# Two of a step's 32 exponential groups computed on VectorE, and a norm spread over three steps

### What is the reference?

```python
Q, K, V = X @ Wq + bq, X @ Wk + bk, X @ Wv + bv
scores = einsum('bhqd,bhkd->bhqk', q, k) / sqrt(16)
attn = softmax(scores, axis=-1)
out = einsum('bhqk,bhkd->bhqd', attn, v)
out = out.transpose(0, 3, 2, 1).reshape(b, s, 256)
x = layernorm(x + out @ Wo + bo)
gate = silu((x @ w_gate) * s_gate); up = (x @ w_up) * s_up
x = layernorm(x + ((gate * up) @ w_down) * s_down)
```

### Which lines change?

VectorE computes two groups in each step from step 2 on: the even group of tiles 3 and 9, or of 4 and 10 in the steps that also carry parts of a norm. It scales the scores to the bits of a float, splits exponent and fraction with two bitwise operations, and evaluates a polynomial in the fraction, in eight operations on 128x1024. Its coefficients are scaled so that the product with the exponent's bits is the exponential itself, up to the polynomial's error. The products with V of those groups come five places later in their step. A finished chunk's scaling and sums, its statistics and scaling, and its transposed parts now lie in three steps, around the polynomials. The buffers of exponentials are kept by group and no longer by tile. GpSimd's conversion of the down weights comes behind the last polynomial, and ScalarE's queue loads Wq ahead of its part of x.

```diff
--- before.py
+++ after.py
@@ -1,3 +1,4 @@
+import math
 import numpy as np
 import concourse.bass as bass
 from concourse import mybir
@@ -37,9 +38,20 @@
     HALF = 64
     VW = HD + 1
     NSLOT = 2
+    HALVES = 6
     SCALE = float(HD) ** -0.5
     SAFE = 40.0
     EPS = 1e-5
+
+    POLY = [0.497856220586085034, 0.355317066452090582, 0.105596708582285969, 0.0402255823502833695,
+            -0.000948847364620385358]
+    QUARTER = [p * 2.0 ** (2 * j - 1) for j, p in enumerate(POLY)]
+    TO_BITS = SCALE * math.log2(math.e) * 2 ** 23
+    LOWEST = -126.0 * 2 ** 23
+    FRACTION, FOURTH, EXPONENT, BIAS = 0x007FFFFF, 0x3E800000, 0x7F800000, 0x40000000
 
     with ExitStack() as ctx:
         arena_at = (nc.sbuf_base + 63) // 64 * 64
@@ -106,6 +118,10 @@
         r_tmp = place("r_tmp", [P, TPC, HID], f32, at_parts + 24 * KB)
         out_tmp = place("out_tmp", [P, TPC, HID], f32, at_parts + 28 * KB)
 
+        bits = place("bits", [P, 2, CW], i32, at_parts + 16 * KB)
+        mant = place("mant", [P, 2, CW], i32, at_parts + 20 * KB)
+        poly = [place(f"poly{i}", [P, 2, CW], f32, at_parts + 24 * KB + 4 * KB * i) for i in range(2)]
+
         at = region(32 * KB)
 
         qy = place("qy", [P, CH, KO, 2, CW], f32r, at)
@@ -129,7 +145,7 @@
         sg = place("sg", [P, 2, CW], f32, at + 4 * KB)
 
         at = region(33 * KB)
-        probs = place("probs", [P, 3, NQ, CW], f32, at)
+        probs = place("probs", [P, HALVES, 2, CW], f32, at)
         at32 = place("at32", [P, KO, VW, UW], f32, at + 24 * KB)
         attn_q = [place(f"attn_q{i}", [P, HD, UW], f32, at + 29 * KB + 2 * KB * i) for i in range(2)]
         xt_hi = place("xt_hi", [P, KO, S], f32r, at)
@@ -186,6 +202,11 @@
         q_loaded = [sem(f"q_loaded{i}") for i in range(NSLOT)]
         scores_ready = sem("scores_ready")
         exp_done = sem("exp_done")
+        poly_read = sem("poly_read")
+        poly_bits = sem("poly_bits")
+        poly_exponent = sem("poly_exponent")
+        poly_step = sem("poly_step")
+        poly_done = sem("poly_done")
         pv_done = sem("pv_done")
         attn_saved = sem("attn_saved")
         at_put = [sem(f"at_put{i}") for i in range(2)]
@@ -266,6 +287,33 @@
 
             return 16 * 2 * NQ * 2 if quad == 0 else 16 * (2 * NQ + 2)
 
+
+        def poly_tiles(s):
+
+            if s < 2:
+                return []
+            return [4, 10] if s > QUADS and s % QUADS else [3, 9]
+
+        def value_order(s):
+
+            behind = {3: 8, 4: 9, 9: 14, 10: 15}
+            late = {behind[kt]: kt for kt in poly_tiles(s)}
+            others = [kt for kt in range(UPS) if kt not in poly_tiles(s)]
+            return [late[i] if i in late else others.pop(0) for i in range(UPS)]
+
+        ORDER = [value_order(s) for s in range(STEPS)]
+        BY_POLY = [2 * (UPS * s + kt) for s in range(STEPS) for kt in poly_tiles(s)]
+        POLY_NO = {g: n for n, g in enumerate(BY_POLY)}
+        BY_ACT = [g for g in range(2 * UPS * STEPS) if g not in POLY_NO]
+        ACT_NO = {g: n for n, g in enumerate(BY_ACT)}
+
+        def products_of(g):
+
+            s, kt = g // 2 // UPS, g // 2 % UPS
+            return UPS * s + (kt if g % 2 else ORDER[s].index(kt)) + 1
+
         def part_of(c, k, part):
 
             if k < 2:
@@ -483,15 +531,15 @@
                                         ).then_inc(ln1_rstd, 1)
 
             pool.wait_ge(late_loaded, 16 * 3)
-            for c in range(LAST):
+            for c in range(LAST - 1):
                 ln1_power(c)
 
 
             pool.wait_ge(scores_ready, 2 * UPS * (STEPS - QUADS + 1))
             nc.gpsimd.tensor_copy(wg[:], gate8[:].bitcast(i8)).then_inc(ffn_w_ready, 1)
             nc.gpsimd.tensor_copy(wu[:], up8[:].bitcast(i8)).then_inc(ffn_w_ready, 1)
-            for quad in range(2, QUADS):
-                pool.wait_ge(k_loaded[quad], keys_of(quad))
+            ln1_power(LAST - 1)
+            pool.wait_ge(poly_done, len(BY_POLY))
             nc.gpsimd.tensor_copy(wd[:], down8[:].bitcast(i8)).then_inc(ffn_w_ready, 1)
 
             for c in range(LAST):
@@ -509,10 +557,10 @@
 
         @block.scalar
         def _(act):
+            act.dma_start(w_raw[:, 0, :].rearrange("p (k n) -> p k n", k=KO),
+                          Wq.rearrange("(k p) n -> p k n", p=P)).then_inc(w_loaded[0], 16)
             for d in range(2, CH):
                 act.dma_start(x_tok[UW * d:UW * (d + 1), 0:TPC, :], x_view[0, d]).then_inc(x_loaded[0], 16)
-            act.dma_start(w_raw[:, 0, :].rearrange("p (k n) -> p k n", k=KO),
-                          Wq.rearrange("(k p) n -> p k n", p=P)).then_inc(w_loaded[0], 16)
             act.dma_start(bq_c[:], bq.rearrange("(k p) -> p k", p=P),
                           allow_slow_non_contiguous=True).then_inc(bias_loaded, 16)
             act.dma_start(bk_c[:], bk.rearrange("(k p) -> p k", p=P),
@@ -554,16 +602,17 @@
 
 
             act.wait_ge(v_psum, TT // 2)
-            for g in range(2 * UPS * STEPS):
-                u, p = g // 2, g % 2
+            waited = 0
+            for n, g in enumerate(BY_ACT):
                 ring = g % 3
 
                 act.wait_ge(scores_ready, g + 1)
-                if p == 0 and u >= 3:
-
-                    act.wait_ge(pv_done, u - 2)
+                if n >= HALVES and products_of(BY_ACT[n - HALVES]) > waited:
+
+                    waited = products_of(BY_ACT[n - HALVES])
+                    act.wait_ge(pv_done, waited)
                 nc.scalar.activation(
-                    probs[:, u % 3, 2 * p:2 * p + 2, :].rearrange("p a b -> p (a b)"),
+                    probs[:, n % HALVES, :, :].rearrange("p a b -> p (a b)"),
                     ps[:, 2 * ring:2 * ring + 2, :].rearrange("p a b -> p (a b)"),
                     ACT.Exp, bias=0.0, scale=SCALE).then_inc(exp_done, 1)
 
@@ -756,19 +805,68 @@
                 nc.vector.tensor_tensor(qy[:, c, ko, 1, :], ps[:, bank, :], qy[:, c, ko, 0, :].bitcast(f32), ALU.subtract
                                         ).then_inc(yt_ready, 1)
 
+            def exponentials(n):
+
+                g = BY_POLY[n]
+                ring, res = g % 3, poly[n % 2]
+                mant_f, bits_f = mant.bitcast(f32), bits.bitcast(f32)
+                if n == 0:
+
+                    for quad in range(2, QUADS):
+                        dve.wait_ge(k_loaded[quad], keys_of(quad))
+                if n:
+                    dve.wait_ge(poly_done, n)
+                dve.wait_ge(scores_ready, g + 1)
+                nc.vector.tensor_scalar(bits[:], ps[:, 2 * ring:2 * ring + 2, :], TO_BITS, LOWEST, ALU.mult, ALU.max
+                                        ).then_inc(poly_read, 1)
+                dve.wait_ge(poly_read, n + 1)
+                nc.vector.tensor_scalar(mant[:], bits[:], FRACTION, FOURTH, ALU.bitwise_and, ALU.bitwise_or
+                                        ).then_inc(poly_bits, 1)
+                dve.wait_ge(poly_bits, n + 1)
+                nc.vector.tensor_scalar(bits[:], bits[:], EXPONENT, BIAS, ALU.bitwise_and, ALU.bitwise_xor
+                                        ).then_inc(poly_exponent, 1)
+                if n >= 2:
+
+                    dve.wait_ge(pv_done, products_of(BY_POLY[n - 2]))
+                nc.vector.scalar_tensor_tensor(res[:], mant_f[:], QUARTER[4], mant_f[:], ALU.add, ALU.mult
+                                               ).then_inc(poly_step, 1)
+                for i in (3, 2, 1):
+                    dve.wait_ge(poly_step, 4 * n + 4 - i)
+                    nc.vector.scalar_tensor_tensor(res[:], res[:], QUARTER[i], mant_f[:], ALU.add, ALU.mult
+                                                   ).then_inc(poly_step, 1)
+                dve.wait_ge(poly_exponent, n + 1)
+                dve.wait_ge(poly_step, 4 * n + 4)
+                nc.vector.scalar_tensor_tensor(res[:], res[:], QUARTER[0], bits_f[:], ALU.add, ALU.mult
+                                               ).then_inc(poly_done, 1)
+
             dve.wait_ge(bo_added, TT // 2)
             for s in range(STEPS):
-                save_attn(s)
                 c = s // QUADS - 1
-                if s >= QUADS and s % QUADS == 0:
+                if s:
+                    save_attn(s - 1)
+                tiles = [POLY_NO[2 * (UPS * s + kt)] for kt in poly_tiles(s)]
+
+                stage = s % QUADS if c >= 0 else 0
+                if stage == 1:
                     scale_attn(c)
+                if stage == 2:
+                    ln1_stats(c)
+                if stage == 3:
+                    ln1_parts(c, 0)
+                if tiles:
+                    exponentials(tiles[0])
+                if stage == 1:
                     ln1_add(c, 0)
+                if stage == 2:
+                    ln1_scale(c)
+                if stage == 3:
+                    ln1_parts(c, 1)
+                if tiles:
+                    exponentials(tiles[1])
+                if stage == 1:
                     ln1_add(c, 1)
-                    ln1_stats(c)
```

(38 more changed lines are left out.)

### What did one profiled run look like?

The page is one execution under the profiler, slowest core; times in us unless marked ns, Lnnn a source line. Parts: engine busy times, 40 slices in busy tenths (PEclk is TensorE's granted clock), DMA queues, the critical chain, the costliest instruction groups (busy, mean ns, idle before and its releaser), DMA issues.

```text
span 638.8 us, 9678 instructions
## 1 busy us (share of the span) xinstructions
PE 621.4 (97%) x3952; PEld 260.8 (41%) x3952; DVE 150.0 (23%) x284; ACT 531.6 (83%) x611; POOL 54.7 (9%) x51
## 2 busy tenths in 40 slices
PE   7997999999999999999999999999999999999985
PEld 6892222222222323222233222222323225978965
DVE  5672000000001201000012100001231003677784
ACT  3536999999999899999999999999899996353360
POOL 5606000000000000000000000000120000102011
PEclk9996999999999999999999999999999999999997
DMA  9666882211102010101110101112010000101102
GB/s 195 116 101 81 119 120 41 33 20 23 25 11 62 10 27 11 28 8 30 42 32 4 32 11 27 23 16 61 9 27 10 4 7 6 39 1 34 33 11 56
DMA packets 36180, 24.68 MB, mean 39 GB/s; under 512 B 24930, under 2 KB 30946, under 8 KB 35538
## 3 DMA queue, kind: packets, MB, share of 16 engines
q1 hardware_dynamic: 34644, 23.22, 21.6%
q10 hardware_dynamic: 1488, 0.79, 0.5%
HBM read 6.56 MB, written 4.33 MB: 17 GB/s over the span
## 4 chain that ended last, share of the span: by engine, by line
PE 94%; DVE 2%; DMA 1%; ACT 1%; issue 1%; ACTq 0%; POOLq 0%; POOL 0%; DVEq 0%
PE ps L1056 39%; PE ps L1040 33%; PE ps L1159 9%; PE ps L915 5%; PE ps L1137 4%; PE ps L1080 2%; DMA w_raw<-in_L_attn_Wq 1%; ACT probs L565 1%; PE ps L1097 1%; PE ps L901 0%; DVE h_lo L813 0%; DVE h L828 0%; DVE xt_lo L620 0%; PE ps L947 0%; DVE out_tmp L806 0%
## 5 line engine op out<-in xcount | busy, mean ns | idle before, releaser
L565 ACT ACTIVATE probs<-ps 128x1024 f32<-128x1024 f32 x512 | 470.7, 1417 | 23.7 <-PE ps L1040 23.7
L1056 PE MATMUL ps<-probs,v_all 128*17 128x512 f32 x2048 | 271.0, 601 | 0.5 <-ACT probs L565 0.4
L1040 PE MATMUL ps<-q_slot,k_stack 51*128 51x512 f32 x1024 | 229.3, 492 | 3.4 <-issue 2.8
L1040 PEld LDWEIGHTS ps<-q_slot,k_stack 51*128 51x128 f32 x1024 | 93.9, 185 | 264.7 <-ACT probs L565 246.4
L707 DVE COPY attn_q<-ps 128x512 f32<-128x512 f32 x16 | 11.1, 692 | 373.0 <-PE ps L1056 373.0
L584 ACT ACTIVATE sg<-ps,sgate_c 128x512 f32<-128x512 f32 x32 | 22.1, 691 | 48.5 <-PE ps L1159 48.5
L1056 PEld LDWEIGHTS ps<-probs,v_all 128*17 128x17 f32 x2048 | 34.0, 95 | 68.6 <-issue 62.8
L482 POOL TENSOR_TENSOR rstd<-var_eps,minus_half 128x4 f32<-128x4 f32 x4 | 4.1, 1022 | 406.2 <-DVE var_eps L739 406.2
L1159 PE MATMUL ps<-qy,wg 128*128 128x512 f32 x128 | 35.6, 400 | 0.0
L1137 PE MATMUL ps<-wd,h_hi 128*128 128x256 f32 x128 | 32.4, 293 | 3.0 <-DVE h_lo L813 3.0
L1159 PE MATMUL ps<-qy,wu 128*128 128x512 f32 x128 | 34.4, 391 | 0.0
(11 more groups left out here) (85 smaller groups left out, 278.6 us busy)
## 6 DMA issues: line engine op xcount, KB each, us to landing
q_slot<-qy SPq DMA_DIRECT2D x64, 64.0 KB
k_stack<-k_part SPq DMA_DIRECT2D x12, 256.0 KB
at_dram<-attn_q SPq DMA_DIRECT2D x64, 34.0 KB
at<-at_dram SPq DMA_DIRECT2D x8, 272.0 KB, 2.9
q_slot<-qy SPq DMA_DIRECT2D x64, 32.0 KB
x_tok<-in_L_attn_X SPq DMA_DIRECT2D x14, 128.0 KB, 7.0
k_stack<-k_part SPq DMA_DIRECT2D x12, 128.0 KB
out<-out_tmp SPq DMA_DIRECT2D x12, 128.0 KB, 2.2
```

The costliest lines, as they stand in the source:

```text
L565: nc.scalar.activation(probs[:, u % 3, 2 * p:2 * p + 2, :].rearrange("p a b -> p (a b)"), ps[:, 2 * ring:2 * ring + 2, :].rearrange("p a b ...
L1040: last = nc.tensor.matmul(ps[:, 2 * ring + half, :], k_stack[s % QUADS][base:base + ROWS, p, kt * P:(kt + 1) * P], q_slot[slot][base:base ...
L1056: last = nc.tensor.matmul(ps[32 * hh:32 * hh + VW, ACC, :], v_all[:, kt, NQ * (s % QUADS) + hh, :], probs[:, u % 3, hh, :], start=(kt == 0 ...
```

### How long did it take before?

| | |
|---|---|
| median of 3 runs | 639.54 us |
| profiled execution | 640.51 us, span 638.8 us |
| TensorE (PE) busy | 621.4 us, 97% |
| ScalarE (ACT) busy | 531.6 us, 83% |
| VectorE (DVE) busy | 150.0 us, 23% |
| GpSimd (POOL) busy | 54.7 us, 9% |
| granted TensorE clock, mean | 0.986 |
| chain that ended last, by engine | PE 94%, DVE 2%, DMA 1%, ACT 1%, issue 1% |
| chain that ended last, some lines | L1056 39%, L1040 33%, `w_raw<-in_L_attn_Wq` 1% |

### Did it help?

The edit saved 2.5% of the run time.

The kernel after took 622.96 us, the median of 4 runs (621.14 to 624.36), beside 639.44 us for the kernel before in the same job: a ratio of 0.9749, 95% interval 0.972 to 0.9779, that is 16.5 us less. The profiled execution took 624.36 us, its span 622.6 us.

A forecast was written before the change was run, and what follows sets the result against it. ScalarE's exponentials were taken to bound the attention loop. From 639.5 us, 25.7 came off for 28 groups and 0.5 for the start, 3 and 1 were added for statistics and projection steps: given as 618.3, called 617, range 612 to 624.

The forecast's parts named there:

- What bounds the loop: Attention loop: ScalarE's exponentials set the pace, 0.919 us a group, 29.4 us a step against TensorE's 26.3.
- The step that failed: Attention loop: 28 groups off ScalarE save 25.7 us, nearly all showing, as ScalarE's 27.6 us a step exceed TensorE's 26.3.
- The projections: Three steps with an output projection: they become bound by TensorE and lose about 1 us in all.
- The statistics steps: Three steps with statistics and scaling: VectorE nearly full, score banks freed late, 1 us lost in each.
- The start: Kernel start: query weights loaded ahead of x give at most about 1 us; 0.5 counted because x lands later.
- The sum: Whole kernel: 639.5 - 25.7 + 3 + 1 - 0.5, given as 618.3 us, stated as 617 because losses were guessed high.
- The forecast way to slower: Attention loop: passes of twice 1225 ns make VectorE set the pace in 14 steps, 788 us; slower given 0.04.

### Why was the prediction right in direction and range, and short by 6 us?

The forecast was 617 us, 612 to 624, faster with a chance of 0.95. Measured: 622.96, a gain of 16.5 us where 22.5 were forecast.

- **What bounds the loop: right.** The prediction took ScalarE's exponentials as the bound, 0.919 us a group, with TensorE somewhat faster behind it (26.3 us for a step's 16 tiles where ScalarE needs 29.4). The main cause of the gain is that VectorE takes 28 of ScalarE's 512 groups of exponentials: with all groups put back on ScalarE and the rest of the change kept, the kernel took 637.36 us, and the attention loop 446.3 us where the kernel after took 431.9.
- **The step that failed: that nearly all of the 25.7 us should show, because ScalarE's 27.6 us a step stay above TensorE's 26.3.** Of the 28 x 0.9175 = 25.7 us that the loop could gain it gained 15.0. The prediction compared two sums per step, 27.6 us of ScalarE against 26.3 of TensorE. But the loss is where a group is taken out: ScalarE there wants its next scores a whole 0.92 us sooner, and TensorE is at most a ring of three score groups ahead and has a product with V to do first. ScalarE waits 0.17 us for them, and its pipelined exponentials break off once more: a stretch of 19 takes 17.52 us, 0.1 more than 19 x 0.9175. That is 0.27 us a group, 0.53 us a step: 28.06 measured instead of 27.53, 7.4 us in 14 steps. With that one product with V cut to 64 of 512 queries the steps took 27.50 us and the kernel 615.88 us; with three of VectorE's eight passes left out they stayed at 28.06 (28.05 to 28.07), and TensorE never waited for VectorE's first pass, which frees the banks. That is what shows the cause to be TensorE's lead and not VectorE.
- **The projections: engine right, size too small.** 1 us was set aside in all for three steps in which TensorE also does the output projection and was to be the bound. They gained 0.47 us instead of the plain steps' 1.30: 3 x 0.83 = 2.5 us more. The projections stood one tile behind the groups taken out, where TensorE had just spent its lead, and ScalarE's wait grew from about 1.2 to 1.63 us. Put three and five tiles behind, the wait was 1.2 us again, the step took 31.04 to 31.06 us instead of 31.52, and the kernel 620.11 us, with the same work for TensorE: it is the lead that is short here too, and not the step's sum. The transposes, which the prediction left out, cost 0.25 us in each of three steps: 0.8 us. 7.4 + 2.5 + 0.8 = 10.7 us, which is the whole of 25.7 - 15.0.
- **The statistics steps: 3 us set aside for nothing.** The prediction saw VectorE nearly full there, and the scores' banks freed late. These steps took 28.06 us like the plain ones. A group on VectorE took 8.9 us (261.53 to 270.46), not 10: the two bitwise passes, which read and write SBUF, took 694 ns each, and the six others about 1225.
- **The start: size too small, by how much is less sure.** 0.5 us was allowed for loading Wq ahead of x, with at most 1. With that alone the kernel before took 637.27 us, 1.9 us less than 639.17, by the interval 0.8 to 2.9. In the profile before, the first long run of products started at 12.01 us, in the kernel after at 9.94, but with x put first again in the kernel after at 10.36: part of the difference is the load of Wq itself, which took 7.66 us in one execution and 6.01 in another.
- **The end: not foreseen, and no part of the change.** From the last copy of the accumulator to the end the kernel after took 106.6 us and the one before 105.5, with the same instructions; the last section has the reason.
- **The sum: an error of 1 us, and some luck.** 639.5 - 25.7 + 3 + 1 - 0.5 is 617.3 and not the 618.3 that stands there; the prediction took a bit off as its losses were guessed high, and came to 617 all the same. (26.3 is 26.2 by its own rows, 16 x 1.64.) That 622.96 lies in the range of 612 to 624 owes something to the 3 us set aside for the statistics steps, which lost nothing: they stood in for part of the 7.4 us of waits that the prediction didn't name.

The two kinds of passes, in the groups of instructions on VectorE after the change (busy us, mean ns of one):

```profile
L820 DVE TENSOR_SCALAR bits<-ps 128x1024 int32<-128x1024 f32 x28 | 34.3, 1225 | 40.9 <-PE ps L1141 40.5
...
L826 DVE TENSOR_SCALAR bits<-bits 128x1024 int32<-128x1024 int32 x28 | 19.4, 694 | 1.0
```

The Trainium skill (VectorE: DVE Perf Modes, "Mode 2×_2P — use both read ports for one tensor") has it that an operation with a single source, in SBUF on both sides, does two elements a cycle even at 32 bits, and that a PSUM operand rules this out. The trace agrees: 694 ns from SBUF, 1225 ns for the pass of the same kind that reads the scores from PSUM (as float32, where the other reads integers).

The Trainium skill (Perfetto Trace Analysis, "Optimization Strategy") reads a gap that keeps repeating on the engine that should be saturated as a possible sign that there are too few buffers in SBUF or PSUM for the next tile. Here the gap is 0.17 us twice a step and the ring has three groups, with all eight banks taken; a longer ring wasn't tried, so no run here shows that it would close the gap. What the kernel with the product with V cut short did show is the other side of it: once TensorE had less to do, it stood idle itself for want of free banks, 0.35 us before the next scores' weights until ScalarE was done and 0.38 us until VectorE's first pass was.

The forecast way to slower, passes of twice 1225 ns, was excluded by their 1225 and 694 ns.

### What carries over to other kernels?

When work is moved off the bounding engine, don't compare the sums of a stage only: ask at each place where an instruction is taken out how far ahead the next engine is, because its lead is what the buffers between them hold, here three groups, and it comes back at the difference of the two paces (about 0.2 us a tile: 1.84 less 1.64). Keep events that spend the same lead several tiles apart; moving the projections alone was worth 0.7 us for each chunk. And test which engine is short by making each of them shorter by itself: 103 us off VectorE changed nothing, while a product with V shortened from 1.05 to 0.31 us at the right place gave back 0.28 us each time (28.06 to 27.50 us for a step with two of them).

### What did the runs show of the hardware that had not been expected?

The stretch behind the attention loop took 103.9 to 104.0 us in four of the experiments' kernels, with the same instructions there, 105.4 and 106.6 us in the other two, and 106.6 us in the kernel after. The difference is TensorE's granted clock near the end. The kernel after, in windows of 4 us (length, busy time of each engine with instructions, PEclk = granted clock, DMA share, GB/s):

```profile
604.00:608.00 4.00, 2.04 (x9) 2.04 (x10) 1.82 (x3) 0.82 (x2) 0.00 (x0) 0.63 0.54 131
608.00:612.00 4.00, 4.00 (x22) 4.00 (x20) 1.61 (x5) 0.00 (x0) 0.39 (x1) 0.52 0.00 0
```

The kernel with three of VectorE's eight passes left out, in its answering windows:

```profile
603.60:607.60 4.00, 2.02 (x17) 2.02 (x18) 1.84 (x3) 0.80 (x2) 0.00 (x0) 1.00 0.56 133
607.60:611.60 4.00, 4.00 (x36) 4.00 (x35) 3.29 (x11) 0.00 (x0) 0.55 (x1) 1.00 0.00 0
```

In both TensorE had stood idle for about 3 us before its last products. In one the clock is then at its lower level (1.2 GHz) for most of both windows, and 22 matmuls fit where 36 do at the full 2.4 GHz. Before the change there was such a dip too, a shorter one (105.5 us in all). So a pause of the same length sometimes costs up to 2.7 us and sometimes nothing. The kernel after took 621.14 and 621.6 us with a mean clock of 0.993, and 624.32 and 624.36 us with 0.986, which is why differences of 1 or 2 us between kernels are read here from the loop in the traces rather than from the medians.

The load of Wq, issued behind two pieces of x at 1.73 us in both cases, took 7.66 us in the execution before the change and 6.01 in the kernel after with x put first again. That alone moves the first long run of products by 1.65 us (12.01 to 10.36).
